# Gate logits moved from TensorE to VectorE, and the routing factor from the expert output to the latent rows

### What does this kernel compute?

```python
logits = hidden @ gate_w                       # (tokens, 8)
routing_weights, _ = top_k(logits, 2)
h = relu(hidden @ up_w) ** 2                   # (tokens, 2048)
shared_out = h @ down_w
x_latent = hidden @ fc1_w                      # (tokens, 512)
expert_out = x_latent @ expert_w
moe_out = expert_out * sum(routing_weights)    # one factor per token
routed_out = moe_out @ fc2_w
ffn = layernorm(shared_out + routed_out, gamma, beta)
out = x + tanh(g_ffn) * ffn
```

### What was edited?

The gate no longer uses TensorE. ScalarE reorders the 128 x 64 gate tile, it is stored to a DRAM scratch, and from there each expert's row of 1,024 is broadcast to all partitions (eight loads of 512 KB on the queue of the weights, four behind the third `up` unit and one behind every third unit after it). In the down stage ScalarE copies the normalised rows into four PSUM banks, and VectorE makes the logits by 32 multiply-and-sum operations of 128 x 512. The two-highest sum scales the latent rows (before the expert product) and not the expert output; `latT` and the expert product move to the end of the down stage, behind all 16 chunks of `down_w`, and `fc2` comes last. The `ones` matmul goes.

```diff
-    s += [("fc1", 0, 0), ("ln2T", 1, 0), ("ln2T", 1, 1), ("fc1", 0, 1), ("lat", 0), ("fc1", 1, 0), ("gate",)]
-    s += [("latT", 0), ("fc1", 1, 1), ("gateT",), ("lat", 1), ("up", 0), ("latT", 1), ("rbc",), ("up", 1)]
-    s += [("exp", j) for j in range(LT)] + [("up", j) for j in range(2, UT)]
-    s += [("down", c) for c in range(DC - HELD["down"])]
+    s += [("fc1", 0, 0), ("ln2T", 1, 0), ("ln2T", 1, 1), ("fc1", 0, 1), ("lat", 0), ("fc1", 1, 0), ("fc1", 1, 1), ("lat", 1)]
+    s += [("up", j) for j in range(UT)] + [("down", 0), ("xnP", 0, 0), ("xnP", 0, 1), ("down", 1), ("xnP", 1, 0), ("xnP", 1, 1)]
+    s += [("logits",)] + [("down", c) for c in range(2, LAT_AT)] + [("latT", tt) for tt in range(TT)]
+    s += [("down", c) for c in range(LAT_AT, DOWN_A)] + [("exp", j) for j in range(LT)]
+    s += [("down", c) for c in range(DOWN_A, DC - HELD["down"])]
     s += [("downL", tt, h, held("down", DC)) for tt in range(TT) for h in range(2)]
...
+LAT_AT = 15
+DOWN_A = 16
+GATE_STORE = U_Q + 4
+GATE_LOADS = {U_UP + 2: (0, 1, 2, 3), U_UP + 5: (4,), U_UP + 8: (5,), U_UP + 11: (6,), U_UP + 14: (7,)}
...
-EXTRA = [U_O + 6, U_O + 9, UNITS - 1]
+EXTRA = [U_O + 6, U_O + 9, UNITS - 4, UNITS - 3]
+EXTRA_AT = {("down", DC - HELD["down"] - 2): [UNITS - 4], ("down", DC - HELD["down"] - 1): [UNITS - 3]}
...
             for u in range(U_Q, UNITS):
                 load_unit(u)
-                if u == U_EXP:
+                if u == GATE_STORE:
+                    sp.wait_ge(gate_turned, 1)
+                    sp.dma_start(gate_dram.rearrange("e p k -> p e k"), gate_by_expert[:, :, :]).then_inc(gate_stored, 16)
+                for e in GATE_LOADS.get(u, ()):
+                    if e == 0:
+                        sp.wait_ge(gate_stored, 16)
+                        when_full(sp, ("pv", SLOTS - 1))
+                        sp.wait_ge(o_ready, KV - 1)
+                    sp.dma_start(gate_bc[:, e, :],
+                                 gate_dram[e].rearrange("p k -> (p k)").partition_broadcast(P)).then_inc(gate_loaded[e], 16)
+                if u == U_UP + 2:
...
+                elif kind == "xnP":
+                    tt, h = s[1:]
+                    b, n = BANK[s]
+                    act.wait_ge(read[b], n - 1)
+                    rows_of = slice(h * P // 2, (h + 1) * P // 2)
+                    copy(bank[b][:, :].rearrange("q (p k) -> q p k", k=KC),
+                         xn[:, tt, :].rearrange("q (k p) -> q p k", k=KC)[:, rows_of, :]).then_inc(full[b], 1)
+                elif kind == "exp":
                     b = when_full(act, s)
-                    copy(r_bc[:, :], bank[b][:, 0:SEQ]).then_inc(read[b], 1)
...
+                    copy(moe_hi[:, s[1], :], bank[b][:, 0:SEQ]).then_inc(moe_hi_done, 1)
...
+            def routing_weights():
+                link(v_.tensor_tensor(logits[:, :, :], logit_parts[:, 0], logit_parts[:, 1], ALU.add))
+                for tt in range(TT):
+                    op = v_.max(top8[:, tt, :], logits[:, tt, :])
+                link(op)
+                link(v_.tensor_tensor(r_sum[:, :], top8[:, :, 0], top8[:, :, 1], ALU.add))
+                for tt in range(TT):
+                    when_read(dve, ("fc1", tt))
+                    v_.tensor_scalar(lat_rows[:, tt, :], lat_rows[:, tt, :], r_sum[:, tt:tt + 1], None,
+                                     ALU.mult).then_inc(lat_scaled, 1)
...
+                elif kind == "logits":
+                    for n in range(EXPERTS * 2 * TT):
+                        e, job = n // (2 * TT), ("xnP", n % (2 * TT) // 2, n % 2)
+                        if n % (2 * TT) == 0:
+                            dve.wait_ge(gate_loaded[e], 16)
+                        b = when_full(dve, job)
+                        if n - 2 >= 2 * TT * (EXPERTS - 1):
+                            when_read(dve, ("xnP", (n - 2) % (2 * TT) // 2, n % 2))
+                        elif n >= 2:
+                            dve.wait_ge(gate_product, n - 1)
+                        tt, h = job[1:]
+                        op = v_.scalar_tensor_tensor(products[:, n % 2, :], bank[b][:, :], 1.0,
+                                                     gate_bc[:, e, h * HALF:(h + 1) * HALF], ALU.mult, ALU.mult,
+                                                     accum_out=logit_parts[:, h, tt, e:e + 1])
+                        op.then_inc(gate_product if e < EXPERTS - 1 else read[b], 1)
+                    for tt in range(TT):
+                        for h in range(2):
+                            when_read(dve, ("xnP", tt, h))
+                    routing_weights()
+                elif kind == "exp":
+                    b = when_full(dve, s)
+                    dve.wait_ge(moe_hi_done, s[1] + 1)
+                    lo(moe_lo[:, s[1], :], bank[b][:, 0:SEQ], moe_hi[:, s[1], :]).then_inc(read[b], 1)
...
-                elif kind == "gate":
-                    pe.wait_ge(gate_ready, 1)
-                    when_read(pe, ("ln2T", TT - 1, 1))
-                    b = when_free(s)
-                    for kc in range(KC):
-                        g_w = gate_w[:, kc, :, :].rearrange("p a e -> p (a e)")
-                        mm(bank[b][0:2 * EXPERTS, 0:SEQ], g_w, x_hi[:, kc, :], start=kc == 0, stop=False)
-                        op = mm(bank[b][0:2 * EXPERTS, 0:SEQ], g_w, x_lo[:, kc, :], start=False, stop=kc == KC - 1)
-                    op.then_inc(full[b], 1)
...
-                elif kind == "rbc":
-                    pe.wait_ge(ones_ready, 2)
-                    pe.wait_ge(diag_ready, 1)
-                    b = when_free(s)
-                    mm(bank[b][:, 0:SEQ], ones[:, :], r_diag[:, :], start=True, stop=True).then_inc(full[b], 1)
```

More of the change, by code:

```diff
@@ L57 @@
 U_FC1 = U_O + OT
[L58 to L63, removed]
+U_UP = U_FC1 + KC // FC1_KC
+U_DOWN = U_UP + UT
+LAT_AT = 15
+DOWN_A = 16
+U_EXP = U_DOWN + DOWN_A
+U_DOWN_B = U_EXP + LT // 2
+UNITS = U_DOWN_B + DC - DOWN_A
+UNIT_DOWN = [c + (U_DOWN if c < DOWN_A else U_DOWN_B - DOWN_A) for c in range(DC)]
+GATE_STORE = U_Q + 4
+GATE_FIRST = 8
+GATE_LOADS = {U_UP + 2: (0, 1, 2, 3), U_UP + 5: (4,), U_UP + 8: (5,), U_UP + 11: (6,), U_UP + 14: (7,)}
 STAGES = 4
@@ L192, in bank_plan @@
             jobs += [s[:2]] if s[2] == 0 else []
-        elif s[0] not in ("kvA", "o", "oL", "down", "downL", "osplit", "lat"):
+        elif s[0] not in ("kvA", "o", "oL", "down", "downL", "osplit", "lat", "logits"):
             jobs += [s]
@@ L197, in bank_plan @@
              "q": (5, 6, 5, 6) + (5, 2) * (OT // 2), "max": (3, 4), "score": (0, 1), "pv": (6, 7, 6, 7, 6, 5, 7, 5), "oR": (2, 3, 4, 6),
-             "ln2T": (0, 1, 6, 7), "gate": (2,), "gateT": (3,), "fc1": (5, 4), "latT": (0, 1), "rbc": (2,), "exp": (3, 4, 5, 0),
+             "ln2T": (0, 1, 6, 7), "fc1": (5, 4), "xnP": (7, 0, 1, 6), "latT": (7, 0), "exp": (1, 6, 7, 0),
              "up": (6, 7, 1), "downR": (2, 3, 4, 5)}
@@ L230, in unit_of @@
     if s[0] == "up":
-        return UNIT_UP[s[1]]
+        return U_UP + s[1]
     if s[0] == "down":
-        return U_DOWN + s[1]
+        return UNIT_DOWN[s[1]]
     return None
@@ L243 @@
 EARLY = [U_O + 4, U_O + 5]
-EXTRA = [U_O + 6, U_O + 9, UNITS - 1]
-EXTRA_FREE = {U_O + 6: ("score", SLOTS - 3, KT - 1), U_O + 9: ("score", SLOTS - 1, KT - 1), UNITS - 1: ("exp", LT - 1)}
-RING_UNITS = [u for u in range(U_Q, UNITS) if u not in EXTRA + EARLY and not U_FC1 <= u < U_UP0]
+EXTRA = [U_O + 6, U_O + 9, UNITS - 4, UNITS - 3]
+EXTRA_FREE = {U_O + 6: ("score", SLOTS - 3, KT - 1), U_O + 9: ("score", SLOTS - 1, KT - 1)}
+RING_UNITS = [u for u in range(U_Q, UNITS) if u not in EXTRA + EARLY and not U_FC1 <= u < U_UP]
 RING_AT = {u: n for n, u in enumerate(RING_UNITS)}
@@ L269, in split_plan @@
         elif u is not None and s[0] != "o":
-            plan[s] += ahead(u)
-        if s == ("down", DC - HELD["down"] - 1):
-            plan[s] += EXTRA[2:]
+            plan[s] += sorted(EXTRA_AT.get(s, []) + ahead(u))
         if s[0] == "oL" and s[1:3] in FC1_SPLITS:
@@ L275, in split_plan @@
         elif s[0] == "oL" and s[3][-1] < OT - 1:
-            plan[s] += [U_UP0]
+            plan[s] += [U_UP]
         elif s == ("fc1", 0, 1):
-            plan[s] += [U_UP0 + 1, U_EXP]
+            plan[s] += [U_UP + 1, U_UP + 2]
     return plan
@@ L284 @@
 assert [u for s in STEPS for u in SPLITS[s]] == list(range(U_Q + RING - 1, UNITS)), SPLITS
-COUNTED = [U_O + c for c in range(OT - 1)] + [U_DOWN + c for c in range(DC - 1)]
+COUNTED = [U_O + c for c in range(OT - 1)] + UNIT_DOWN[:DC - 1]
 LO_POOL = [u for u in range(UNITS) if u not in LO_DVE]
-SPLIT_TILES = [s for s in STEPS if s[0] in ("exp", "up")]
-T_ORDER = {s: n for n, s in enumerate(SPLIT_TILES)}
 def layer_kernel(nc, x, ctxT, g_x, g_f, w_kv, w_q, w_o, w_fc1, w_exp, w_up, w_down, w_gate, gamma, beta, out):
@@ L329, in layer_kernel @@
         lat_lo = place("lat_lo", [P, LT, SEQ], F32R, r_q + 4 * K)
-        extra_hi = [place(f"extra_hi{n}", [P, DIM], F32R, r_q + 8 * K * n) for n in range(2)]
```

(158 more changed lines are left out.)

29 lines of the change are left out of this document (10 added, 19 removed).

### Where does the old version spend its time?

One profiled execution on the slowest core, in us unless ns is written; L12 is line 12 of the kernel. 1 busy time (PEld: TensorE's weight loads), 2 busy tenths in 40 slices (PEclk: granted clock), 3 DMA queues, 4 the chain that ended last, 5 costly groups with the idle time before them and its releaser, 6 DMA issues.

```text
span 300.0 us, 4235 instructions; the slowest of 8 cores (296.0 to 300.0 us)
## 1 busy us (share of the span) xinstructions
PE 287.8 (96%) x1561; PEld 246.2 (82%) x1561; DVE 159.7 (53%) x288; ACT 170.0 (57%) x283; POOL 206.7 (69%) x113
## 2 busy tenths in 40 slices
PE   7889999999999999999999999999999999999990
PEld 7778999988988988778888877898888888888780
DVE  4337339674584976876464633597666500000375
ACT  3536697457768878988651571546656544344200
POOL 0267065769787799983979323497899899998600
PEclk9999999999999999999999999999999999999997
DMA  6997015531240141352356284154756768686003
GB/s 149 281 286 264 9 51 160 172 134 45 72 141 9 63 140 40 109 188 89 93 187 168 50 271 143 26 184 140 211 151 200 203 190 228 222 205 206 12 20 120
DMA packets 13508, 42.24 MB, mean 141 GB/s; under 512 B 1840, under 2 KB 3120, under 8 KB 13488
## 3 DMA queue, kind: packets, MB, share of 16 engines
q1 hardware_dynamic: 13200, 41.98, 46.9%
q10 hardware_dynamic: 288, 0.00, 0.0%
HBM read 40.93 MB, written 1.05 MB: 140 GB/s over the span
## 4 chain that ended last, share of the span: by engine, by line
PE 78%; ACT 5%; DMA 4%; POOL 4%; DVE 4%; SPq 2%; issue 1%; DVEq 0%; ACTq 0%
PE bank L1108 15%; PE bank L1110 14%; PE bank L1109 14%; PE bank L1114 10%; PE bank L1115 5%; DMA kv_st<-in_w_kv 4%; PE bank L1147 2%; PE bank L1338 2%; PE bank L1352 2%; PE bank L1339 2%; PE bank L1340 2%; PE bank L1353 2%; PE bank L1354 2%; POOL p_lo L742 2%; POOL w_lo L742 2%; ACT w_hi L550 1%
## 5 line engine op out<-in xcount | busy, mean ns | idle before, releaser
L742 POOL TENSOR_TENSOR w_lo<-w_st,w_hi 128x1024 fp32r<-128x1024 f32 x57 | 138.0, 2438 | 46.4 <-ACT w_hi L550 46.4
L550 ACT ACTIVATE w_hi<-w_st 128x1024 fp32r<-128x1024 f32 x57 | 59.6, 1052 | 22.8 <-PE bank L1110 16.1
L1114 PE MATMUL bank<-x_parts,w_hi 128*128 128x512 f32 x128 | 45.8, 402 | 0.0
L1115 PE MATMUL bank<-x_parts,w_lo 128*128 128x256 f32 x128 | 35.9, 281 | 0.0
L742 POOL TENSOR_TENSOR p_lo<-t,p_hi 128x512 fp32r<-128x512 f32 x24 | 30.7, 1292 | 4.3 <-ACT p_hi L683 4.2
L1114 PEld LDWEIGHTS bank<-x_parts,w_hi 128*128 128x128 f32 x128 | 24.1, 188 | 6.1 <-POOL w_lo L742 0.3
L1108 PE MATMUL bank<-x_parts,w_hi 128*128 128x256 f32 x96 | 27.4, 286 | 0.2 <-DVE k_lo L865 0.2
L1109 PE MATMUL bank<-x_parts,w_hi 128*128 128x256 f32 x96 | 27.1, 282 | 0.0
L1110 PE MATMUL bank<-x_parts,w_lo 128*128 128x256 f32 x96 | 27.1, 282 | 0.0
L952 DVE TENSOR_REDUCE row_max<-bank 128x1 f32<-128x512 f32 x32 | 21.6, 690 | 8.6 <-PE bank L1147 8.1
L1115 PEld LDWEIGHTS bank<-x_parts,w_lo 128*128 128x128 f32 x128 | 24.2, 189 | 0.0
(11 more groups left out here) (196 smaller groups left out, 712.1 us busy)
## 6 DMA issues: line engine op xcount, KB each, us to landing
w_st<-in_w_down SPq DMA_DIRECT2D x20, 512.0 KB, 4.7
w_st<-in_w_up SPq DMA_DIRECT2D x16, 512.0 KB, 4.2
w_st<-in_w_q SPq DMA_DIRECT2D x12, 512.0 KB, 4.2
w_st<-in_w_o SPq DMA_DIRECT2D x12, 512.0 KB, 3.4
w_st<-in_w_fc SPq DMA_DIRECT2D x4, 512.0 KB, 4.0
kv_st<-in_w_kv SPq DMA_DIRECT2D x4, 384.0 KB, 13.7
w_st<-in_w_kv SPq DMA_DIRECT2D x3, 384.0 KB, 8.9
rows<-in_x SPq DMA_DIRECT2D x2, 512.0 KB, 14.6
```

Source lines behind the costliest of these rows:

```text
L550: copy = lambda o, i_: nc.scalar.activation(o, i_, ACT.Copy)
L742: return nc.gpsimd.tensor_tensor(out_, x32, hi.bitcast(F32), ALU.subtract)
L1114: mm(bank_.rearrange("p (a s) -> p a s", a=2), w, parts, start=first, stop=False)
L1115: return mm(bank_[:, 0:SEQ], wl, parts[:, 0, :], start=False, stop=final)
```

### How long did it take before?

| | |
|---|---|
| time, median of 3 runs | 299.74 us (299.66 to 300.27) |
| span of the profiled execution, slowest core | 300.0 us (cores 296.0 to 300.0) |
| TensorE busy | 287.8 us, 96% |
| GpSimd busy | 206.7 us, 69% |
| ScalarE busy | 170.0 us, 57% |
| VectorE busy | 159.7 us, 53% |
| DMA | 42.24 MB, 141 GB/s |

### What was predicted before the run?

The prediction took TensorE to bound the kernel from fc1 to the last chunk. 299.74 - 2.7 (matmuls and switching taken out) + 0.8 (waiting at the end) = 297.8 us, range 296.6 to 299.8.

### What happened to the run time?

New time over old: 0.989, so faster.

The kernel after takes 296.5 us (median of 4 runs, 296.29 to 296.71), the kernel before 300.0 us in the same comparison (299.66 to 300.46). The ratio is 0.989, interval 0.9873 to 0.9907: about 3.3 us faster.

What follows compares the result with a forecast made beforehand.

Steps and rivals of the forecast that it cites:

- Matmuls taken out: On TensorE: gate matmuls 1.85 us, turning back 0.22, spreading of the factor 0.25, about 0.4 at switches; 2.7 us saved.
- The latent transposes, the expert product and fc2 only move: On TensorE: these steps change place in the order without being taken out; no time was charged or credited.
- The new wait at the end: Last weight unit: VectorE's expert low part ready at 12.6 us, TensorE wants it at 12.0; 0.8 us waiting.
- Hidden work: Down stage: 32 VectorE products, 0.7 us each, some 23 us, hidden because latent rows are wanted only after 40 us.
- The strongest case against: Up stage: broadcasts delay weight loads about 2.3 us each, TensorE waits some 4 us, time 301.2 us; chance of slower 0.12.

### Why the direction was right and the gain too small

**Main cause.** TensorE is the limit from fc1 to the last chunk, and the change shortens that stretch from 121.75 to 118.52 us, by 3.23 us; the time falls by about 3.3 us (ratio 0.989, interval 0.9873 to 0.9907). Two things do it. With the new order alone and the gate still on TensorE, the stretch was 120.82 us, 0.93 us shorter, and the kernel took 298.76 us: fewer pauses, and no spreading matmul. The gate's move from TensorE to VectorE gives the other 2.30 us, from 120.82 to 118.52. With the gate left out and the old order kept, the stretch was 2.44 us shorter and the kernel took 297.0 us. That number is not to be added to the 0.93: both of these runs lack the spreading matmul (0.25 us), and in the old order 0.48 us went into a longer pause.

**Matmuls taken out: right.** The forecast summed 1.85, 0.22 and 0.25 us from the rows, and 0.4 us of switching, to 2.7 us. With the gate left out, the time from the first fc1 matmul to the last matmul of the second up tile fell from 21.19 to 18.45 us, 2.74 us.

**"The latent transposes, the expert product and fc2 only move": this step failed.** They moved away from three places where TensorE paused, and the forecast gave the move no price. Counted by starts of matmuls, the step to the expert product took 0.37 us where 0.12 is usual: 0.25 us. VectorE's latent low part ended at 192.13 and the product started at 192.23. Behind the expert product a weight load waited for GpSimd, and the steps there took 0.22 us more than usual. And the last weight unit waited for its low part, a VectorE operation of 2.58 us that ended at 283.54 with TensorE ready at 283.48: with that operation in two halves the stretch was 0.37 us shorter. The three make 0.84 us, and the new order has none of them. With the spreading matmul (0.25 us) added and the new wait (0.31 us, below) taken off that is 0.78 us, and the order alone measured 0.93; the 0.15 us between them is open. For the first two pauses the traces show the end of the wait beside its releaser; only the third was taken away by itself.

**The new wait at the end: right in kind, too large.** The forecast had TensorE want the first expert low part 12.0 us after the fifteenth down chunk begins, get it at 12.6, and charged 0.8 us, more than its own two marks give. The chunk begins at 264.18 (266.90, where the transposes start, less 2.72 for a chunk). TensorE wanted it at 276.26, 12.1 us on, and started at 276.45, 12.3 us on: a wait of 0.2 us. On the one core of the same execution that did not wait, the stretch was 0.31 us shorter, which is the wait's whole price.

So the sum 2.7 - 0.8 = 1.9 should have been 2.7 + 0.8 - 0.3 = 3.2 us; 3.23 were measured. The direction came from the matmuls taken out. The gain was too small by a term put at nothing, and by one taken as 0.8 instead of 0.3.

**Hidden work: right.** The 32 products took 0.69 us each, with a read of the accumulator of 0.08 us, and ran from 230.64 to about 252.5 us, 22 us, where 23 were forecast; the latent rows were wanted at 266.90. With broadcasts, copies and products left out, the stretch was 118.52 us, the same as with them, and the kernel took 296.27 us. The strongest case against, weight loads delayed by broadcasts until TensorE waits 4 us, did not come: in the up stage DMA was at 0.86 of its time instead of 0.61 and the loads of `up` weights landed after 6.0 us instead of 3.7 (medians; 4.2 in the kernel before), and TensorE was busy for 22.00 of 22.00 us. The longest wait for a weight unit in that stage, on any of the eight cores, was 0.23 us. The price given for that case, 301.2 us, does not come out of its terms either: 299.74 - 2.7 + 4 is 301.0 us, and 301.8 with the 0.8 us.

### What carries over to other kernels?

Before work is moved off a saturated engine, list each pause of that engine in the part that is reordered, of 0.3 us too, and follow each to the operation that ends with it; moving a step away from such a place is worth the pause, and taking work out just ahead of one gives a part back (here 0.48 us). When each core's start is noisy, compare a stretch between two matmuls that both kernels have, and do it on every core. Here it agreed within 0.06 us on all eight cores of the kernel before and of the new order alone, and told differences that single times could not. Where one core differs from the others, as the 118.21 us among 118.5, it may show a wait that is there or not, and so its price. A term that is the difference of two estimated marks should be charged as that difference, with the error of both.

### What did the runs show of the hardware?

- **VectorE beside GpSimd.** The products read one operand from PSUM and one from SBUF, and left GpSimd alone: its low parts between 228 and 260 us had a median of 2.42 us beside them and 2.41 us where the products were left out.

```profile
L771 POOL TENSOR_TENSOR w_lo<-w_st,w_hi x13: 2392/2421/2477, 228.4 to 257.4; 128x1024 fp32r<-128x1024 f32 x13
```

```profile
L770 POOL TENSOR_TENSOR w_lo<-w_st,w_hi x14: 2392/2412/2577, 228.3 to 260.0; 128x1024 fp32r<-128x1024 f32 x14
```

- **Who starts first.** VectorE's low part of the last unit reads both operands from SBUF. On the slowest core of the kernel after it started 0.62 us behind GpSimd's (272.58) and took 2.87 us, GpSimd's 2.40. On core 5 of the same execution it started 0.35 us ahead of GpSimd's (270.88 and 271.23), and took 1.47 us, GpSimd's 3.38. The same stood on the slowest core where the products were left out:

```profile
272.27 1.33 DVE L824 TENSOR_TENSOR w_lo<-w_st,w_hi 128x1024 fp32r<-128x1024 f32 x1 [2.85 <-ACT w_hi L572]
```

```profile
272.49 3.38 POOL L770 TENSOR_TENSOR w_lo<-w_st,w_hi 128x1024 fp32r<-128x1024 f32 x1
```

The one that comes second pays for the other's rest: GpSimd's ended 2.26 us behind the end of VectorE's on core 5, and VectorE's 1.09 us behind the end of GpSimd's on the slowest core, not far from what each takes when it comes first (2.40 and 1.33 to 1.50). The Trainium skill, page "SBUF — State Buffer", section "Who interferes with whom", states both: a VectorE instruction with at most one SBUF input does not contend with GpSimd (outside its 2-port modes), and one with two SBUF inputs does, against a GpSimd instruction that reads SBUF. Its section on the two sides of SBUF says the pair of ports is "an **exclusive lock**, not a bandwidth split". The trace agrees with each, by the numbers above.

- **"Issue" can be a wait.** Idle time of TensorE booked as "issue" (0.39 and 0.44 us in the kernel before) ended 0.07 and 0.11 us behind a VectorE operation, and the second went with that operation in halves. Where an engine checks more than one thing ahead of an instruction, look in the other engines' timelines for what ends at that moment.
